# A new order of GpSimd's work in the attention phase: rstd, weight split, bias, then scatters

## What was changed

In each batch of the loop GpSimd now does rstd first, then the first weight split, the bias and the second weight split, and last a number of scatters given by a table. Scatters are counted in one list over all tiles (4 for each tile, 16 for each batch). Before, each turn from batch 3 on did half a batch's scatters before rstd and half behind it. After, turns 3, 4, 5, 6 and 7 do 4, 8, 12, 20 and 20 scatters, and the other 64 come after the last rstd of the phase.

```diff
+SENT = (0, 0, 0, 0, 4, 12, 24, 44, 64)
...
-            def dispatch(b, tiles):
-
-                w = b // WB
-                if tiles[0] == 0:
-                    pool.wait_ge(slots_ready, b + 1)
-                    pool.wait_ge(x1_kept, b + 1)
-                for t in tiles:
-                    for j in range(TOP_K):
-                        pool.indirect_dma_start(xs_dram[w], bass.IndirectOffsetOnAxis(ap=slots[:, b, t, j:j + 1], axis=0),
-                                                x_all[:, b, t, :], None).then_inc(dispatched[b], 16)
+            def dispatch(rows):
+
+                for k, j in rows:
+                    b, t = k // TT, k % TT
+                    if t == 0 and j == 0:
+                        pool.wait_ge(slots_ready, b + 1)
+                        pool.wait_ge(x1_kept, b + 1)
+                    pool.indirect_dma_start(xs_dram[b // WB], bass.IndirectOffsetOnAxis(ap=slots[:, b, t, j:j + 1], axis=0),
+                                            x_all[:, b, t, :], None).then_inc(dispatched[b], 16)
...
+            rows = [(k, j) for k in range(NB * TT) for j in range(TOP_K)]
...
             for b in range(2, 5):
+                rstd_of(b - 1)
                 split_lo(2 * b - 2)
                 x_plus_bias(b + 1)
-                if b >= 3:
-                    dispatch(b - 3, range(0, 2))
-                rstd_of(b - 1)
                 split_lo(2 * b - 1)
-                if b >= 3:
-                    dispatch(b - 3, range(2, TT))
+                dispatch(rows[SENT[b]:SENT[b + 1]])
+            rstd_of(4)
             split_lo(PAIRS - 1)
             x_plus_bias(6)
-            for b in range(5, NB + 1):
-                dispatch(b - 3, range(0, 2))
-                rstd_of(b - 1)
-                dispatch(b - 3, range(2, TT))
-            dispatch(NB - 2, range(TT))
-            dispatch(NB - 1, range(TT))
+            for b in range(5, NB):
+                dispatch(rows[SENT[b]:SENT[b + 1]])
+                rstd_of(b)
+            dispatch(rows[SENT[NB]:])
```

## The computation

```python
# attention, for each batch
q, k, v = split_heads(x @ Wq + bq), split_heads(x @ Wk + bk), split_heads(x @ Wv + bv)
q, k = elu(q) + 1.0, elu(k) + 1.0
kv = einsum('bhsd,bhse->bhde', k, v)
attn = einsum('bhsd,bhde->bhse', q, kv)          # heads put together again
x = layernorm(x + (sigmoid(x @ Wg + bg) * attn) @ Wo + bo)
# experts
scores = softmax(x @ gate_w.T)                   # best 2 of 4 groups, then best 4 experts
c[token, expert] = scores of the 4 chosen experts, else 0
a = silu(x @ w1[e]) * (x @ w3[e])                # for each expert e
y = sum over e of (a @ w2[e]) * c[:, e]
z = (silu(x @ ws1) * (x @ ws3)) @ ws2            # shared expert
x = layernorm(x + y + z)
```

## The kernel as it stood

| what | value |
|---|---|
| time, median of 3 runs | 768.86 us (768.73 to 770.65) |
| profiled execution: time, span | 772.42 us, 770.7 us |
| busy, share of the span | TensorE 519.0 us (67%), VectorE 449.7 us (58%), GpSimd 326.7 us (42%), ScalarE 276.2 us (36%) |
| mean granted TensorE clock | 0.859 |
| chain of waits, share of the span | TensorE 36%, VectorE 16%, issue 16%, GpSimd 11%, another core or an unknown queue 8% |
| GpSimd, scatters (L440) | 128, 128.5 us busy |
| GpSimd, weight splits (L423) | 18, 29.2 us busy |

### Profiler output for the unedited kernel

How to read it: one execution, slowest core, us unless ns; L and a number is a source line. 1 busy time by engine, 2 the same in 40 slices (tenths; PEclk the granted TensorE clock), 3 DMA queues, 4 the chain that set the end, 5 groups by cost and what they waited for, 6 DMA issues and landing times.

```text
span 770.7 us, 13397 instructions
## 1 busy us (share of the span) xinstructions
PE 519.0 (67%) x3490; PEld 367.5 (48%) x3491; DVE 449.7 (58%) x1236; ACT 276.2 (36%) x546; POOL 326.7 (42%) x348
## 2 busy tenths in 40 slices
PE   3986929291977782479998777398484869974600
PEld 1554615161544352457886566276372758532300
DVE  3579753665567764247775443158373756463774
ACT  3243322232043240146665554255242546310100
POOL 3243457588567665700000003423544310475764
PEclk9998959696989998879999999599795989985755
DMA  6225253625463322446567667366574756333333
GB/s 191 75 63 183 70 203 107 221 96 211 144 202 108 115 97 95 137 130 200 188 201 234 216 225 218 110 182 206 158 217 149 211 185 188 94 95 104 116 109 102
DMA packets 98902, 118.56 MB, mean 154 GB/s; under 512 B 9760, under 2 KB 88624, under 8 KB 98864
## 3 DMA queue, kind: packets, MB, share of 16 engines
q1 hardware_dynamic: 86032, 84.55, 34.4%
q0 software_dynamic: 12288, 33.57, 14.0%
q10 hardware_dynamic: 544, 0.00, 0.0%
HBM read 55.17 MB, written 62.91 MB: 153 GB/s over the span
## 4 chain that ended last, share of the span: by engine, by line
PE 36%; DVE 16%; issue 16%; POOL 11%; another core or an unknown queue 8%; SPq 6%; ACT 4%; DMA 3%; ACTq 0%; POOLq 0%; DVEq 0%
POOL expert_in L440 5%; PE t L1322 4%; PE h_odd L1137 3%; PE h_odd L1139 3%; PE h_even L1137 3%; PE h_odd L1138 3%; PE h_even L1139 3%; PE h_even L1138 3%; POOL we_lo L423 2%; DVE x_all L1046 2%; PE t L1144 2%; DVE x_sb L701 2%; SPq L318 1%; PE h_even L1180 1%
## 5 line engine op out<-in xcount | busy, mean ns | idle before, releaser
L440 POOL DMA_INDIRECT expert_in<-x_all,slots x128 | 128.5, 1004 | 55.0 <-issue 36.0
L450 POOL DMA_INDIRECT q_fm<-expert_out,result_of x32 | 31.9, 997 | 225.3 <-DMA expert_out<-q_exp 187.2
L1015 DVE TENSOR_TENSOR xsT_lo<-t,xsT_hi 128x512 bf16<-128x512 f32 x96 | 66.1, 689 | 67.0 <-ACT xsT_hi L601 51.1
L1137 PE MATMUL h_odd<-xsT_hi,we_hi 128*128 128x256 f16 x192 | 54.5, 284 | 28.5 <-issue 17.1
L450 POOL DMA_INDIRECT wa_stage<-expert_out,result_of x64 | 62.9, 982 | 19.2 <-issue 18.7
L601 ACT ACTIVATE xsT_hi<-t 128x512 f16<-128x512 f32 x96 | 56.6, 590 | 36.5 <-remote 26.0
L1322 PE MATMUL t<-ident,kv 128*128 128x128 f32 x384 | 62.6, 289 | 9.9 <-DVE x_all L991 8.1
L1137 PE MATMUL h_even<-xsT_hi,we_hi 128*128 128x256 f16 x192 | 55.5, 289 | 13.0 <-issue 9.0
L622 ACT ACTIVATE wa_hi<-x_sb 128x256 f16<-128x256 f32 x96 | 40.0, 417 | 62.0 <-DVE x_sb L1026 57.9
L1144 PE MATMUL t<-ident,x_sb 128*128 128x128 f32 x64 | 14.9, 409 | 68.8 <-DVE xT_lo L653 54.2
L1348 PE MATMUL y<-we_hi,wa_hi 128*128 x96 | 27.7, 288 | 43.5 <-DVE wa_lo L1035 28.1
(11 more groups left out here) (206 smaller groups left out, 1426.9 us busy)
## 6 DMA issues: line engine op xcount, KB each, us to landing
kv<-expert_in SPq DMA_DIRECT2D x96, 256.0 KB
expert_out<-k_min SPq DMA_DIRECT2D x48, 256.0 KB
expert_out<-q_exp SPq DMA_DIRECT2D x48, 256.0 KB
expert_in<-wa_stage SPq DMA_DIRECT2D x16, 512.0 KB
expert_in<-wa_stage SPq DMA_DIRECT2D x32, 256.0 KB
stage<-in_L_ffn_w SPq DMA_DIRECT2D x48, 128.0 KB
x_in<-in_L_attn_x SPq DMA_DIRECT2D x8, 512.0 KB
out<-gated SPq DMA_DIRECT2D x8, 512.0 KB
```

The costliest lines, as they stand in the source:

```text
L440: pool.indirect_dma_start(xs_dram[w], bass.IndirectOffsetOnAxis(ap=slots[:, b, t, j:j + 1], axis=0), x_all[:, b, t, :], None).then_inc(dis ...
L450: pool.indirect_dma_start(y_got[i][:, j, :], None, ys_dram[w], bass.IndirectOffsetOnAxis(ap=result_of[:, b, t, j:j + 1], axis=0)).then_inc ...
L1015: dve.tensor_tensor(xsT_lo[r % 2][:, :, :], t_bank[r % 2][:, :].rearrange("p (c n) -> p c n", c=KC), xsT_hi[r % 2][:, :, :], ALU.subtract) ...
L1137: pe.matmul(dst, sta_hi, mov_hi, start=start, stop=False)
```

## Timing with the edit

Slower: a run takes 5.3% more time than it did.

The changed kernel takes 812.09 us (median of 10 runs, 807.32 to 814.37), against 770.74 us (768.45 to 773.74) for the kernel before in runs beside them: the ratio is 1.0527, with a 95% interval of 1.0500 to 1.0555. The profiled execution took 804.23 us with a span of 802.5 us (770.7 us before); its mean granted clock was 0.839 (0.859 before). The engines are as busy as before (TensorE 528.3 us, VectorE 450.6, ScalarE 275.6, GpSimd 326.6), so the time went into waits and gaps.

A forecast was written before the change was run, and what follows sets the result against it. The prediction took the chain of waits through GpSimd's rstd in the attention phase to set the end: 768.9 - 23.1 (rstd waits returned) + 7 (longer stalls) = 753 us, range 739 to 790.

The forecast's parts named there:

- 23.1 us back: Attention phase, turns 3 to 5: rstd put ahead of split, bias and scatters returns nearly all of VectorE's 23.1 us idle time.
- 7 us for longer stalls: Start of the experts: the last 64 scatters, a run of some 81 us, overlap it; 7 us charged for longer stalls.
- VectorE's waits for rstd: Before the normalise in turns 3, 4 and 5: VectorE idle 8.54, 6.01 and 8.52 us while GpSimd is busy.
- runs of 20 scatters fit into a batch: Attention phase: at 0.96 + 0.30 us per scatter, runs of 20 fit into a batch without delaying its rstd.
- two stalls of 15.35 and 12.74 us on ScalarE: Kernel before: ScalarE idle for something outside the engines, going on about 2.5 us after runs of 16 scatters ended.
- a third one, 4.21 us amid a run of 8: An earlier VectorE stall of 4.21 us ended amid a run, so stalls need not last as long as the scatters.
- The prediction's rival: Late batches and experts' start: stalls last until scatters pause, holding them until some 350 us; about 790 us, slower 0.34.

## Looking back

### Why the prediction was wrong

The prediction was 753 us, from 768.9 us: 23.1 us back because rstd no longer waits behind scatters and weight splits, less 7 us for longer stalls at the start of the experts. The time was 812.09 us, 5.3% above the kernel before.

- **The gain was real, up to batch 4.** VectorE's waits for rstd (8.54, 6.01 and 8.52 us) disappeared. By the rstd of batch 4 the changed kernel was 32.9 us ahead. That is more than 23.1 us; up to there it had also issued 12 scatters instead of 40. In each of the three batches 3.3 to 3.4 us were lost again because the weight split and the bias now ran beside the normalise (4.67 to 4.82 us instead of 1.38 us), which the prediction had not counted.
- **The step that failed is the charge of 7 us for longer stalls.** In its place the kernel lost 68.5 us against the kernel before: 25.4 us between the rstd of batch 4 and that of batch 7, and 43.1 us between the latter and the second transposes of expert rows (39.5 us before, 82.6 us after). About 4 us came back later, and the span ended 31.8 us later than before. That runs of 20 scatters fit into a batch was right as far as GpSimd goes: it stood idle for 11.3 and 5.7 us ahead of the rstds behind them. The batches themselves grew longer.
- **The main cause is the run of scatters without a pause.** While GpSimd issues an indirect scatter every 1.27 us, TensorE's results reach VectorE and ScalarE late: 0.04 us after the matmul's end where no scatter was near, 2.5 and 10.8 us in two runs of 20, 53.0 us in a run of 48, where VectorE stood still for 42.6 us and ScalarE for 43.3 us, and TensorE started one matmul in 2.8 us. With a GpSimd instruction of 1.04 us behind each of the last 64 scatters, and nothing else altered, the changed kernel took 747.0 us against 773.2 us of the kernel before, and the stretch of 82.6 us fell to 27.6 us. With those 64 scatters moved into the experts' phase, still without a pause, it took 822.6 us, and the stall moved with them. For the 25.4 us lost with the runs of 12, 20 and 20 the evidence is weaker: VectorE's unexplained waits grew there from 7.9 to 36.2 us, but no run took the pauses to those runs alone.
- **The 26 us won by the pauses are not the predicted 23.1 us.** In the kernel with a pause behind each of the last 64 scatters, the runs of 12, 20 and 20 had spent the whole gain: at the rstd of batch 7 it was 5.1 us behind the kernel before. It won its time after that, where the kernel before lost 15.35 and 12.74 us to runs of 16 of its own. So the pauses may be worth as much without the new order; no run shows it.
- **Why the charge was so low.** The trace before had the sign: two stalls of 15.35 and 12.74 us on ScalarE, each of which ended about 2.5 us after a run of 16 scatters. The prediction read a third one, 4.21 us amid a run of 8, as a sign that stalls need not last as long as the scatters. That much was right: in the changed kernel, too, signals came 6.5 and 40.8 us before the end of a run. But it came early in a short run, while the new order had runs of 20 and 48, and it gave no ground for a small charge. The prediction's rival (a stall lasts until the scatters pause, about 790 us; chance 0.34) was nearer: it describes the stall of 42.6 us, the largest, but not all of the shorter ones, and its size was too small still.
- **The number of scatters per batch is not what matters.** With 16 in each batch, as before, but in one run, the new order still took 805.7 us against 773.2 us. The kernel before had split them by its rstd: its order, with 8 scatters, rstd, and 8 more, delayed rstd and also gave TensorE a gap. With three small instructions (3.2 us) behind every eighth scatter the changed kernel took 785.3 us against 778.9 us: no unexplained wait from 262 us to the end of the scatters was longer than 6.3 us, but the pauses held up rstd again, 19.6 us in all.

What in the chip holds TensorE's signals is not shown. A lack of DMA throughput does not explain it: from 259 to 365 us the DMA engines were busy 0.28 of the time on average at 96 GB/s, less than in the stretch from 60 to 155 us (0.45, 150 GB/s). The windows of the changed kernel (stretch, its length, busy us and count of TensorE, its weight loads, VectorE, ScalarE and GpSimd, then granted clock, DMA share, GB/s):

```profile
60.00:155.00 95.00, 73.26 (x408) 45.76 (x406) 75.85 (x244) 38.12 (x59) 47.74 (x45) 0.89 0.45 150
...
259.00:365.00 106.00, 42.48 (x233) 22.01 (x232) 29.07 (x118) 15.44 (x26) 63.03 (x66) 0.64 0.28 96
```

The granted clock of 0.64 in the late stretch goes with a TensorE that was busy for 42.48 of 106 us. The matmuls that started 2.8 us apart took 0.6 us each, so their clock does not explain the gaps between them. The Trainium skill says on the page "SBUF — State Buffer", section "Who interferes with whom", that TensorE and ScalarE never wait on anyone at SBUF; if so, the hold lies elsewhere. The trace shows that TensorE does wait while GpSimd scatters; whether any of it is at SBUF, no run here shows.

### What to carry to other kernels

Where GpSimd issues many indirect DMAs while other engines work, look for waits on TensorE's results that end as "remote" or "issue", and set their ends beside the ends of the scatter runs: this is a cost of the run, not of the instruction that waits. Work that "fills in what is left" was not free here when it was a scatter; try a pause behind each (here one GpSimd instruction of 1.04 us), and spread them as far as their consumer allows. When a variant turns out faster, see at which point of the timeline it got ahead: here it was not where the prediction had looked. A wait that an old order imposed may also have been a pause that something else needed.

### What was not expected of the hardware

- Of TensorE, VectorE and ScalarE only TensorE had late signals: in the run of 48 scatters up to 53 us, while those of the other two came 0.01 us after their instruction.
- TensorE slowed down itself, not only its signals: late in the run of 48 scatters its matmuls and weight loads came one by one, 1.40 us apart (TensorE's weight load at 319.65, its matmul at 321.05), where at other times it started a matmul of this shape every 0.2 to 0.4 us.
- The hold can outlast the run, by 6.9 us after 48 scatters (321.94 to 328.86) and by about 2.5 us after the two runs of 16 in the kernel before. It can also end earlier: in the last run of 16 of the changed kernel ScalarE went on at 362.65 us, 1.6 us before the run's end.
- With a scatter every 2.31 us for 150 us no wait was put down to "remote", while runs of 8 at 1.27 us with pauses of 3.2 us between them still gave waits of up to 6.3 us.
